# A four-layer graph network on one Trainium2 core: the last group of graphs in two halves, HN as one VectorE product, another order of the steps, and TensorE's identity transposes left out

## The chip, the core and the metric

The kernel runs on one core of one Trainium2 chip. The metric is the device time in microseconds of one execution. One execution was taken by the hardware profiler; its engines are TensorE (PE, with its weight loads PEld), VectorE (DVE), ScalarE (ACT), GpSimd (POOL) and SyncE (SP), which only issues transfers here.

## What is computed

128 graphs of 128 nodes with 128 features each, in float32, and one adjacency matrix per graph. Four layers follow each other, each as `h = relu(layernorm(x)); x = x + layer(h, adj)`:

```python
# layer 0: normalized adjacency
adj_norm = deg_inv_sqrt[:, :, None] * (adj + eye) * deg_inv_sqrt[:, None, :]
out = einsum('bnm,bmo->bno', adj_norm, h @ W) + b
# layer 1: convolutions of 1 and 17 taps, messages, and a GRU cell
x_conv = relu(bn(conv17(relu(bn(conv1(h))))) + h)
x_nmp  = (exp(-dist(s)) * adj) @ relu(h @ w_msg.T + b_msg)     # s = h @ w_se.T + b_se
out    = gru([x_conv, x_nmp], h)
# layer 2: masked attention with three weights: left, diagonal, right
att = softmax(h @ h.T / sqrt(128)) * adj, normalized by row
ctx = triu(att) @ (h @ Wl.T + bl) + diag(att) * (h @ Ws.T + bs) + tril(att) @ (h @ Wr.T + br)
out = relu(layernorm(ctx) * ln_w + ln_b)
# layer 3: gated
f_hom = norm * (adj @ (norm * (h @ theta)));  gate = sigmoid(h @ W_t + b_t)
out = elu(gate * f_hom + (1 - gate) * (h @ W_h))
```

## The kernel before

The 128 graphs are worked in 32 groups of four (G = 4); a tile of a group holds nodes or features on the 128 partitions and 4 x 128 columns. Products that need more than the fast form of TensorE are made of a high and a low part each, in three passes (`mm3`). Each layer is cut into small steps, one function each, which belong to one engine: `gruH`, `gruN` and `gruX` are the nine, nine and nine passes of the GRU's products on TensorE, `cv0`, `conv2`, `cv5` and `cvM` those of the wide convolution, `dist` the product behind the exponentials, `hlA` and `hlB` the products of layer 2 for graphs 0 and 1 and for 2 and 3, `ctx_` the attention, `h3T`, `g3`, `hg`, `fhom` those of layer 3, with `h1T`, `h2T`, `h3T`, `gruT` and `sT` as transposes of data.

Five groups are in flight. `one_step(t)` has, for each engine, a list written out by hand in which group t (called a) does layer 0, t-1 (b) and t-2 (c) layer 1 and the beginning of layer 2, t-3 (d) layer 2 and t-4 (e) layer 3. A `head` and a `tail`, also written out, fill and empty this pipeline. All loops are unrolled, so an engine works its list strictly in order. The steps wait for each other by counting semaphores alone: `a_hn3` counts the groups for which ScalarE has written HN, for instance. Every buffer is reused, and many waits protect a buffer or one of the eight PSUM banks: `gruH` (lines 1600 to 1615) writes bank 3, which `hlA` of the group before used, and so waits for `v_hleA` and `v_deA`, the VectorE steps that read it.

The steps that the prediction speaks of: `hleA` and `hleB` (HLR, line 1206, bias onto the three products of layer 2), `deA` and `deB` (DE, line 1211, masked exponentials), `ni` (Q, lines 1181 and 1183) behind ScalarE's tanh `r` (line 750), `dh` (DH), `x1` (X, line 1098, the sum after layer 0) and its statistics `bn1` (ST, MV, NM, lines 1064 to 1072), `h2L` (H2WL, line 1119), `h1L` (H1L, line 1114), `x3` (X3M, line 1279), `out_` (lines 1306 and 1311), `diag` (DG, line 1232). On GpSimd `rs1` to `rs4` make a power of the variance (line 459 and 496), `dl` and `di` multiply DE with the masks (DL, DR, EE), `hsd` the diagonal product, `cd` the differences for the convolution, `lnw` and `lnb` the affine part of layer 2's norm.

HN, the input of `g3`, is relu(layernorm(x)) times the degree norm. ScalarE writes XH3 = relu(x * RS + NR) and then HN = relu(x * SC3 + BI3) with four activations each, and GpSimd makes SC3 and BI3 in `rs3`:

```python
def hn3(g):
    p = g.slot % 2
    act.wait_ge(p_rs[3], g.n + 1)
    affine(HN, X3M[:, p], SC3[:, p], BI3[:, p], ACT.Relu).then_inc(a_hn3, 1)
```

Only in the last group VectorE makes HN, by `hn_v`, as XH3 times the norm. TensorE also has steps without a result, transposes of the identity into a spare bank, 72 in the head and 94 in the tail:

```python
def warm(spare, count):
    for _ in range(count):
        nc.tensor.transpose(PS[:, spare, 0:N], ident, ident)
```

## Time and profile before

| | us |
|---|---|
| median of 3 runs | 1079.91 (1077.05 to 1080.17) |
| the profiled execution | 1078.36 |
| its span, first to last instruction | 1076.6 |
| busy: TensorE / VectorE / ScalarE / GpSimd | 1016.2 / 941.8 / 785.7 / 666.5 |
| mean granted clock of TensorE, share of full speed | 0.991 |

The span is 1.8 us shorter than the profiled execution. Busy shares are means over head, middle and tail; the middle, where five groups are in flight, is the part from about 100 to 990 us.

### The profile page before, as it was taken

To read this page: it belongs to the slowest core of one execution; us is meant where nothing else is said; L and a number is where in the kernel's file an instruction comes from. 1 tells how busy PE (TensorE), PEld (TensorE's weight loads), DVE (VectorE), ACT (ScalarE), POOL (GpSimd) and SP (SyncE) were. 2 spreads that over 40 slices of the span, in tenths; PEclk is the share of its full clock that TensorE was granted. 3 is DMA by queue.
4 is the path that set the end of the run, shared out by engine and by line. 5 is a ranking of instruction groups with operands and counts; after the bars stand their busy time and mean duration, and the time that the engine had idled before them with its cause. 6 is when DMAs were issued, how large, how long until landed. Compare 5 with 4: busy or idle time off the path is not lost.

```text
span 1076.6 us, 21462 instructions
## 1 busy us (share of the span) xinstructions
PE 1016.2 (94%) x7046; PEld 926.8 (86%) x7046; DVE 941.8 (87%) x3150; ACT 785.7 (73%) x1955; POOL 666.5 (62%) x1022
## 2 busy tenths in 40 slices
PE   5999999999999999999999999999999999999974
PEld 5888999888889888889988888998888898888864
DVE  5778999999999999999999999999999999998775
ACT  4566877777777777778777777777777777777653
POOL 6655666666666666666666566666666666666431
PEclk9999999999999999999999999999999999999988
DMA  6100111110111111011111001111101111100000
GB/s 201 31 20 1 30 40 40 41 40 9 33 41 40 40 41 40 1 40 40 41 40 41 23 18 40 40 40 40 40 7 34 41 40 40 40 21 11 11 10 20
DMA packets 69277, 37.95 MB, mean 35 GB/s; under 512 B 2352, under 2 KB 68528, under 8 KB 69168
## 3 DMA queue, kind: packets, MB, share of 16 engines
q1 hardware_dynamic: 69168, 36.59, 11.7%
q8 instruction: 57, 0.93, 0.4%
q14 instruction: 52, 0.43, 0.1%
HBM read 28.19 MB, written 8.39 MB: 34 GB/s over the span
## 4 chain that ended last, share of the span: by engine, by line
PE 63%; DVE 20%; ACT 9%; issue 5%; POOL 3%; DMA 0%; DVEq 0%; SPq 0%; POOLq 0%
PE banks L1563 14%; PE banks L1565 12%; PE banks L1564 12%; PE banks L1575 7%; PE banks L1569 4%; DVE ST L1064 3%; DVE X L1098 3%; PE banks L1774 3%; ACT LRT L725 3%; PE banks L1775 3%; DVE OUT L1311 2%; PE banks L1599 2%; DVE banks L1306 2%; DVE HLR L1206 2%; ACT H2WH L767 1%
## 5 line engine op out<-in xcount | busy, mean ns | idle before, releaser
L1563 PE MATMUL banks<-SH,WHI 128*128 128x256 f32 x576 | 174.1, 302 | 1.5 <-DVE SL L1109 1.5
L1565 PE MATMUL banks<-SH,WLO 128*128 128x256 f32 x576 | 164.3, 285 | 0.0
L1564 PE MATMUL banks<-SL,WHI 128*128 128x256 f32 x576 | 164.1, 285 | 0.0
L668 ACT ACTIVATE XH<-X,NR,RS 128x128 f32<-128x128 f32 x256 | 105.4, 484 | 18.9 <-POOL NR L461 18.5
L1563 PEld LDWEIGHTS banks<-SH,WHI 128*128 128x128 f32 x576 | 108.9, 189 | 2.3 <-issue 2.1
L457 POOL TENSOR_TENSOR VE<-MV,EPS 128x4 f32<-128x4 f32 x96 | 19.3, 201 | 147.9 <-DVE NM L1072 147.9
L1564 PEld LDWEIGHTS banks<-SL,WHI 128*128 128x128 f32 x576 | 109.2, 190 | 0.2
L1565 PEld LDWEIGHTS banks<-SH,WLO 128*128 128x128 f32 x576 | 108.7, 189 | 0.0
L459 POOL TENSOR_TENSOR RS<-VE,MHALF 128x4 f32<-128x4 f32 x96 | 97.5, 1015 | 7.5
L1064 DVE BATCH_NORM_STATS2 ST<-X 128x6 f32<-128x128 f32 x384 | 83.4, 280 | 2.1
L1563 PE MATMUL banks<-SH,SUMH 128*128 128x256 f32 x256 | 75.7, 296 | 0.0
L1564 PE MATMUL banks<-SL,SUMH 128*128 128x256 f32 x256 | 73.4, 287 | 0.0
L1565 PE MATMUL banks<-SH,SUML 128*128 128x256 f32 x256 | 73.3, 286 | 0.0
L445 POOL TENSOR_TENSOR DN<-PW,MHALF 128x12 f32<-128x12 f32 (+1 forms) x32 | 71.4, 2231 | 2.5
L536 POOL TENSOR_TENSOR HSD<-HLR,DG 128x512 f32<-128x512 f32 x31 | 32.3, 1042 | 63.0 <-DVE DG L1232 63.0
L668 ACT ACTIVATE HP<-X,BI,SC 128x128 f32<-128x128 f32 x128 | 52.8, 483 | 23.0 <-POOL BI L451 22.9
L1563 PE MATMUL banks<-H1H,WHI 128*128 128x512 f32 x128 | 55.3, 432 | 13.7 <-DVE DE L1211 12.4
L1569 PE MATMUL banks<-EYE,XH 128*128 128x128 f32 x384 | 57.9, 274 | 10.0 <-ACT XH L668 10.0
L704 ACT ACTIVATE C<-banks,CW 128x512 f32<-128x512 f32 x32 | 24.9, 778 | 58.0 <-PE banks L1565 58.0
L1569 PEld LDWEIGHTS banks<-EYE,XH 128*128 128x128 f32 x384 | 46.3, 140 | 19.3 <-ACT XH L668 11.5
L1206 DVE TENSOR_TENSOR HLR<-banks,ROWV 128x768 f32<-128x768 f32 x64 | 60.7, 949 | 0.5 <-ACT banks L773 0.5
L668 ACT ACTIVATE XH<-X3M,NR,RS 128x128 f32<-128x128 f32 x128 | 52.8, 483 | 10.1 <-POOL BI L482 10.1
(197 smaller groups left out, 3758.1 us busy)
## 6 DMA issues: line engine op xcount, KB each, us to landing
X<-in_x SPq DMA_DIRECT2D x32, 256.0 KB, 4.3
ADJ<-in_adj SPq DMA_DIRECT2D x32, 256.0 KB, 4.5
ADJT<-in_adjT SPq DMA_DIRECT2D x32, 256.0 KB, 3.1
out<-OUT SPq DMA_DIRECT2D x32, 256.0 KB, 3.3
X<-in_split_w SPq DMA_DIRECT2D x1, 512.0 KB, 5.4
WSTAGE<-in_split_w SPq DMA_DIRECT2D x1, 512.0 KB, 6.2
X3M<-in_split_w SPq DMA_DIRECT2D x1, 512.0 KB, 7.0
OUT<-in_split_w SPq DMA_DIRECT2D x1, 512.0 KB, 7.8
```

Of the source, the lines that this page charges most:

```text
L445: pp.tensor_tensor(DN[:, s, own], PW[:, p, own], MHALF[:, own], ALU.pow).then_inc(p_pw[0], 1)
L459: pp.tensor_tensor(RS[k][:, p], VE[k][:, p], MHALF[:, 0:4], ALU.pow).then_inc(p_pw[k], 1)
L536: pp.tensor_tensor(HSD[:], HLR[:, :, 1, 0:D], per_graph(DG[:, g.slot % 2]), ALU.mult).then_inc(p_hsd, 1)
L668: last = aa(dst[:, j], src[:, j], func, scale=scale[:, j:j + 1], bias=bias[:, j:j + 1])
L725: aa(LRT[rows, j], bank("sT")[rows, 1], ACT.Copy)
L1064: last = vv.bn_stats(ST[k][:, j], src[:, j])
L1206: return vv.tensor_tensor(HLR[:, 2 * half:2 * half + 2, :, 0:D], pair_banks(half)[:, D:7 * D].rearrange("p (g w n) -> p g w n", g=2, w=3), ...
L1563: mm(o, wh, hi, start=start, stop=False)
L1564: mm(o, wh, lo, start=False, stop=False)
L1565: return mm(o, wl, hi, start=False, stop=stop)
L1569: last = nc.tensor.transpose(bank(name)[:, j], src[:, j], ident)
L1575: last = mm(bank(name)[:, j], left(j), right(j), start=True, stop=True)
```

## The change

Four things change together.

The last group (number 31) runs from the GRU's tanh on as two half groups, graphs 0 and 1 and graphs 2 and 3. `Group` gets the bounds of its graphs, `half(0)` and `half(1)` are two such groups with numbers 31 and 32, every step from there on works on `g.own`, and the halves have PSUM banks of their own (`LAST`, `LAST_CTX`). The output of the last group is stored in two transfers.

```diff
+LAST = ({"gruT": 3}, {"gruT": 0, "h2T": 0, "h3T": 0, "g3": 0, "fhom": 0, "ex": 2})
+LAST_CTX = (3, 6)
...
+class Group(namedtuple("Group", "n slot turn first_graph end_graph")):
...
+def half(k):
+    return Group(GROUPS - 1 + k, (GROUPS - 1) % ROUND, (GROUPS - 1) // ROUND, 2 * k, 2 * k + 2)
...
-                sp.dma_start(out_d[g.n], OUT[:, g.slot % 2]).then_inc(out_stored[g.slot], 16)
+                sp.dma_start(out_d[g.at][:, g.own], OUT[:, g.slot % 2, g.own]).then_inc(out_stored[g.slot], 16)
...
-                    pe.wait_ge(a_z, g.n + 3)
-                if g.has(-2):
-                    pe.wait_ge(v_ni, g.n + 3)
+                    halves = 1 if nth(g.n + 2).last else 0
+                    pe.wait_ge(a_z, g.n + 3 + halves)
+                    pe.wait_ge(v_ni, g.n + 3 + halves)
```

HN becomes in every group a product of VectorE; ScalarE's `hn3` and GpSimd's SC3 and BI3 go. A new wait keeps `xh3` from overwriting XH3 before VectorE has read it.

```diff
             def rs3(g):
-
-                p = g.slot % 2
-                rstd(3, g)
-                pp.tensor_tensor(SC3[:, p], RS[3][:, p], DN[:, g.slot, 8:12], ALU.mult).then_inc(p_sc3, 1)
-                pool.wait_ge(p_sc3, g.n + 1)
-                pp.tensor_tensor(BI3[:, p], NM[3][:, p], SC3[:, p], ALU.mult).then_inc(p_rs[3], 1)
+                rstd(3, g).then_inc(p_rs[3], 1)
...
             def xh3(g):
                 p = g.slot % 2
+                if g.has(1):
+                    act.wait_ge(v_hn, g.at)
                 act.wait_ge(p_rs[3], g.n + 1)
...
-            def hn3(g):
...
-                affine(HN, X3M[:, p], SC3[:, p], BI3[:, p], ACT.Relu).then_inc(a_hn3, 1)
...
+            def hn(g):
+                dve.wait_ge(a_xh3, g.n + 1)
+                vv.tensor_tensor(HN[:, g.own], XH3[:, g.own], per_graph(DN[:, g.slot, 8:12])[:, g.own],
+                                 ALU.mult).then_inc(v_hn, 1)
```

All identity transposes of TensorE go.

```diff
             pe.wait_ge(eye_in, 16)
-            warm(2, 16)
             pe.wait_ge(weights_in, 48)
...
                 u0(nth(0))
                 y0(nth(0))
-                warm(2, 30)
                 h1T(nth(0))
-                warm(2, 10)
...
+                h3T(half(0))
+                h3T(half(1))
+                g3(half(0))
+                pe.wait_ge(v_out0, 31)
+                pe.wait_ge(v_out, 31)
+                hg(half(0))
+                g3(half(1))
+                fhom(half(0))
+                fhom(half(1))
+                hg(half(1))
```

And head, regular step and tail have another order on TensorE, VectorE, ScalarE and GpSimd. In the regular step TensorE has `gruT` of c ahead of `dist` of b (behind it before), and `y0` of a between two parts of the convolution, ahead of `h2T`:

```diff
                 conv2(b, 1)
+                gruT(c)
                 dist(b)
-                gruT(c)
                 cvM(b)
                 u0(a)
                 conv2(b, 2)
+                y0(a)
                 conv2(b, 3)
                 h2T(c)
-                y0(a)
                 nmp(b)
```

ScalarE has `exp` of b ahead of `hp` of a, `u0e` ahead of `xh2` and `h3H` behind `xcH`; GpSimd has `di` ahead of `dl`, `adji` ahead of `lnw`, and `xb` right behind `rs3`. In the head VectorE's `x1` and `bn1` of group 1 come ahead of `xm` of group 0 and no longer behind it.

VectorE's regular step, from the end of the statistics of X3M to the masked exponentials, before (X is X1 in the source, the first ST that of `bn1`):

```order
L1072 SCALAR_TENSOR_TENSOR NM<-ST,NM 128x4
L1119 TENSOR_TENSOR H2WL<-banks,H2WH 128x2x2x128
L1098 SCALAR_TENSOR_TENSOR X<-banks,DN,XB 128x128 x4
L1064 BN_STATS ST<-X 128x6 x4
L1068 TENSOR_SCALAR NM<-ST 128x4
L1070 BN_AGGR MV<-ST 128x2 x4
L1072 SCALAR_TENSOR_TENSOR NM<-ST,NM 128x4
L1156 TENSOR_TENSOR NML<-banks,NMH 128x512
L1306 SCALAR_TENSOR_TENSOR banks<-banks,X3M 128x512
L1311 SCALAR_TENSOR_TENSOR OUT<-FH,banks 128x512
L1206 TENSOR_TENSOR HLR<-banks,ROWV 128x6x128
L1211 TENSOR_TENSOR DE<-banks,ADJT 128x256 x2
```

and now:

```order
L1142 SCALAR_TENSOR_TENSOR X<-banks,DN,XB 128x128 x4
L1163 TENSOR_TENSOR H2WL<-banks,H2WH 128x2x2x128
L1384 SCALAR_TENSOR_TENSOR banks<-banks,X3M 128x512
L1390 SCALAR_TENSOR_TENSOR OUT<-FH,banks 128x512
L1107 BN_STATS ST<-X 128x6 x4
L1111 TENSOR_SCALAR NM<-ST 128x4
L1113 BN_AGGR MV<-ST 128x2 x4
L1115 SCALAR_TENSOR_TENSOR NM<-ST,NM 128x4
L1201 TENSOR_TENSOR NML<-banks,NMH 128x512
L1273 TENSOR_TENSOR DE<-banks,ADJT 128x256
L1268 TENSOR_TENSOR HLR<-banks,ROWV 128x6x128
```

X went ahead of H2WL, the two products of `out_` between X and its statistics, and the first DE ahead of HLR.

VectorE further on in the same step, from the second HLR on, before:

```order
L1206 TENSOR_TENSOR HLR<-banks,ROWV 128x6x128
L1288 TENSOR_TENSOR H3L<-banks,H3H 128x512
L1174 SCALAR_TENSOR_TENSOR XCL<-banks,XCH 128x2x256
L1114 TENSOR_TENSOR H1L<-banks,H1H 128x512
L1080 TENSOR_REDUCE DEG<-ADJ 128x4
L1082 TENSOR_SCALAR ZD<-DEG 128x4
L1083 TENSOR_SCALAR KEEP<-DEG 128x4
L1084 TENSOR_SCALAR PW<-DEG 128x4
L1086 SCALAR_TENSOR_TENSOR PW<-DEG,ZD 128x4
L1232 TENSOR_REDUCE DG<-EE 128x4
L1064 BN_STATS ST<-X 128x6 x4
```

and now:

```order
L1268 TENSOR_TENSOR HLR<-banks,ROWV 128x6x128
L1294 TENSOR_REDUCE DG<-EE 128x4
L1219 SCALAR_TENSOR_TENSOR XCL<-banks,XCH 128x2x256
L1363 TENSOR_TENSOR H3L<-banks,H3H 128x512
L1158 TENSOR_TENSOR H1L<-banks,H1H 128x512
L1124 TENSOR_REDUCE DEG<-ADJ 128x4
L1126 TENSOR_SCALAR ZD<-DEG 128x4
L1127 TENSOR_SCALAR KEEP<-DEG 128x4
L1128 TENSOR_SCALAR PW<-DEG 128x4
L1130 SCALAR_TENSOR_TENSOR PW<-DEG,ZD 128x4
L1358 TENSOR_TENSOR HN<-XH,DN 128x512
L1107 BN_STATS ST<-X 128x6 x4
```

DG went from behind H1L to ahead of it, and HN is new behind it.

TensorE's end, from `fhom` of group 30 on, before (L1558 are the identity transposes, XH is XH3, the rows L1816 to L1818 are the first three of twelve passes of `hg`; `fhom` of the last group follows behind these):

```order
L1558 MATMUL banks<-EYE 128x128 x40
L1569 MATMUL banks<-EYE,XH 128x128 x4
L1558 MATMUL banks<-EYE 128x128 x6
L1575 MATMUL banks<-ADJT,HN 128x128 x4
L1816 MATMUL banks<-WHI,H3H 128x256
L1817 MATMUL banks<-WLO,H3H 128x256
L1818 MATMUL banks<-WHI,H3L 128x256
```

and now (`hg` has six passes for a half):

```order
L1674 MATMUL banks<-THETA,G3T 128x128 x4
L1668 MATMUL banks<-EYE,XH 128x128 x4
L1674 MATMUL banks<-ADJT,HN 128x128 x2
L1913 MATMUL banks<-WHI,H3H 128x256
L1914 MATMUL banks<-WLO,H3H 128x256
L1915 MATMUL banks<-WHI,H3L 128x256
```

The identity transposes are gone, both halves' `h3T` stand together, and `hg` of the first half stands between the two `g3`; `fhom` of both halves follows, and `hg` of the second is last.

## Rows read from the trace of the kernel before

**Rows 1.** The page: busy time of each engine, and the chain that ended last.

```profile
PE 1016.2 (94%) x7046; PEld 926.8 (86%) x7046; DVE 941.8 (87%) x3150; ACT 785.7 (73%) x1955; POOL 666.5 (62%) x1022
...
PE 63%; DVE 20%; ACT 9%; issue 5%; POOL 3%; DMA 0%; DVEq 0%; SPq 0%; POOLq 0%
```

**Rows 2.** Waits from 180 to 900 us: in total, times, longest.

```profile
DVE H1L L1114 <- ACT H1T L693: 26.6, 23, 1.3
...
PE banks L1563 <- DVE DE L1211: 11.1, 23, 0.6
...
DVE X3M L1279 <- POOL CH L549: 9.6, 23, 0.4
PE banks L1671 <- ACT LRT L726: 8.6, 22, 0.4
```

**Rows 3.** Timeline of TensorE, one period: start, duration, count [idle before].

```profile
494.79 0.50 PE L1671 MATMUL banks<-LRT 128*128 128x512 f32 x1 [0.39 <-ACT LRT L726]
...
509.10 0.28 PE L1565 MATMUL banks<-SH,WLO 128*128 128x256 f32 x1
509.89 0.47 PE L1563 MATMUL banks<-H1H,WHI 128*128 128x512 f32 x1 [0.50 <-DVE DE L1211]
...
526.45 0.50 PE L1671 MATMUL banks<-LRT 128*128 128x512 f32 x1 [0.39 <-ACT LRT L726]
```

**Rows 4.** Timeline of VectorE in the same period.

```profile
503.02 0.13 DVE L1072 SCALAR_TENSOR_TENSOR NM<-ST,NM 128x4 f32<-128x4 f32 x1
503.24 0.69 DVE L1119 TENSOR_TENSOR H2WL<-banks,H2WH 128x512 fp32r<-128x512 f32 x1
503.85 1.12 DVE L1098 SCALAR_TENSOR_TENSOR X<-banks,DN,XB 128x128 f32<-128x128 f32 x4
505.00 0.87 DVE L1064 BATCH_NORM_STATS2 ST<-X 128x6 f32<-128x128 f32 x4
...
520.27 0.69 DVE L1181 SCALAR_TENSOR_TENSOR Q<-banks,Q 128x512 f32<-128x512 f32 x1 [0.29 <-ACT banks L750]
```

**Rows 5.** Timeline of ScalarE in the same period.

```profile
516.30 1.64 ACT L668 ACTIVATE HN<-X3M,BI,SC 128x128 f32<-128x128 f32 x4
```

**Rows 6.** Groups by line, whole span: busy us, mean ns of one.

```profile
L459 POOL TENSOR_TENSOR RS<-VE,MHALF 128x4 f32<-128x4 f32 x96 | 97.5, 1015 | 7.5
...
L1211 DVE TENSOR_TENSOR DE<-banks,ADJT 128x256 f32<-128x256 f32 x64 | 24.3, 415 | 1.3 <-ACT banks L773 1.3
...
L1558 PE MATMUL banks<-EYE 128*128 128x128 f32 x166 | 23.0, 298 | 6.9 <-DMA EYE<-in_eye 6.9
...
L1272 DVE TENSOR_TENSOR HN<-XH,DN 128x512 f32<-128x512 f32 x1 | 0.7, 693 | 0.3 <-ACT XH L668 0.3
```

**Rows 7.** Timelines of VectorE and GpSimd in the tail, two products beside each other.

```profile
1042.69 1.12 DVE L1257 TENSOR_TENSOR DL<-DE,EYE 128x512 f32<-128x512 f32 x1
...
1041.99 1.27 POOL L529 TENSOR_TENSOR EE<-DE,EYE 128x512 f32<-128x512 f32 x1 [0.92 <-DVE DE L1211]
```

**Rows 8.** Timelines of the last group: first tanh, last OUT, last `g3`.

```profile
1023.20 0.66 ACT L750 ACTIVATE banks<-banks,CG 128x512 f32<-128x512 f32 x1 [1.75 <-PE banks L1565]
...
1073.10 0.69 DVE L1311 SCALAR_TENSOR_TENSOR OUT<-FH,banks 128x512 f32<-128x512 f32 x1
...
1063.47 1.86 PE L1575 MATMUL banks<-ADJT,HN 128*128 128x128 f32 x8 [0.18 <-issue]
```

**Rows 9.** Timeline of TensorE in the head.

```profile
6.92 3.59 PE L1558 MATMUL banks<-EYE 128*128 128x128 f32 x16 [6.92 <-DMA EYE<-in_eye]
11.97 1.13 PE L1575 MATMUL banks<-ADJI,HP 128*128 128x128 f32 x8 [1.46 <-ACT HP L668]
13.78 2.08 PE L1575 MATMUL banks<-W,UT 128*128 128x128 f32 x8 [0.69 <-ACT UT L684]
15.65 4.16 PE L1558 MATMUL banks<-EYE 128*128 128x128 f32 x30
```

**Rows 10.** A stretch of the tail: busy us of each engine, PEclk, DMA share, GB/s.

```profile
1060.00:1065.00 5.00, 3.60 (x17) 3.23 (x18) 2.17 (x4) 1.76 (x5) 0.00 (x0) 0.66 0.17 52
```

More of the change, by code:

```diff
@@ L111, in whole, with bank, context @@
             return PS[:, BANKS[name], :]
-        def bank(name):
-            return whole(name).rearrange("p (g n) -> p g n", n=N)
+        def bank(name, g=None):
+            b = LAST[g.second].get(name, BANKS[name]) if g is not None and g.last else BANKS[name]
+            return PS[:, b, :].rearrange("p (g n) -> p g n", n=N)
+        def context(g):
+            if g.last:
+                return PS[:, LAST_CTX[g.second], :].rearrange("p (g n) -> p g n", n=256)[:, :, 0:D + 1]
+            return pair_wide("ctx", D + 1)
         def pair_wide(name, w):
@@ L374, in one_step @@
                     later_weights()
-                elif g is not None and (not isinstance(turn, int) or turn * ROUND + step + 1 < GROUPS):
+                elif g is not None and turn * ROUND + step + 1 < GROUPS:
                     load(g)
-                if d is not None:
+                if d is not None and d.last:
+                    store(half(0))
+                    store(half(1))
+                elif d is not None:
                     store(d)
@@ L527, in di @@
             def di(g):
-                pool.wait_ge(v_de, g.n + 1)
-                pp.tensor_tensor(EE[:], DE[:], mask(0), ALU.mult).then_inc(p_di, 1)
+                if g.last and not g.second:
+                    pool.wait_ge(v_deA, g.at + 1)
+                else:
+                    pool.wait_ge(v_de, g.at + 1)
+                pp.tensor_tensor(EE[:, g.own], DE[:, g.own], mask(0)[:, g.own], ALU.mult).then_inc(p_di, 1)
             def hsd(g):
@@ L1062, in stats @@
                 p = g.slot % 2
-                for j in range(G):
+                for j in g.graphs:
                     last = vv.bn_stats(ST[k][:, j], src[:, j])
@@ L1118, in h2L @@
                 dve.wait_ge(a_h2H, g.n + 1)
-                vv.tensor_tensor(h2_of(H2WL), by_pair(bank("h2T")), h2_of(H2WH).bitcast(F32), ALU.subtract).then_inc(v_h2L, 1)
+                vv.tensor_tensor(h2_of(H2WL, g), by_pair(bank("h2T", g)[:, g.own]), h2_of(H2WH, g).bitcast(F32),
+                                 ALU.subtract).then_inc(v_h2L, 1)
             def at(g):
@@ L1260, in hsd_v @@
             def hsd_v(g):
                 dve.wait_ge(v_diag, g.n + 1)
-                vv.tensor_tensor(HSD[:], HLR[:, :, 1, 0:D], per_graph(DG[:, g.slot % 2]), ALU.mult).then_inc(v_hsd, 1)
+                if g.second:
+                    dve.wait_ge(v_hleB, g.at + 1)
+                else:
+                    dve.wait_ge(v_hleA, g.at + 1)
+                vv.tensor_tensor(HSD[:, g.own], HLR[:, g.own, 1, 0:D], per_graph(DG[:, g.slot % 2])[:, g.own],
+                                 ALU.mult).then_inc(v_hsd, 1)
@@ L1468, in tail @@
                 x2(nth(29))
+                mix(nth(27))
                 bn2(nth(29))
[L1470 removed]
+                out_(nth(27))
                 at(nth(30))
@@ L1541, in tail @@
                 mix(nth(30))
+                hn(half(0))
+                h3L(half(0))
                 out_(nth(30))
-                hn_v(nth(31))
-                h3L(nth(31))
-                gp(nth(31))
-                mix(nth(31))
-                out_(nth(31))
+                hn(half(1))
+                h3L(half(1))
+                gp(half(0))
+                gp(half(1))
+                mix(half(0))
+                mix(half(1))
+                out_(half(0))
+                out_(half(1))
@@ L1553, in _ @@
             mm = nc.tensor.matmul
-            def warm(spare, count):
-                for _ in range(count):
-                    nc.tensor.transpose(PS[:, spare, 0:N], ident, ident)
             def mm3(o, weight, hi, lo, start, stop):
@@ L1565, in mm3, with transposes, products @@
                 return mm(o, wl, hi, start=False, stop=stop)
-            def transposes(name, src):
-                for j in range(G):
-                    last = nc.tensor.transpose(bank(name)[:, j], src[:, j], ident)
-                return last
-            def products(name, left, right):
-                for j in range(G):
-                    last = mm(bank(name)[:, j], left(j), right(j), start=True, stop=True)
+            def transposes(g, name, src):
+                for j in g.graphs:
+                    last = nc.tensor.transpose(bank(name, g)[:, j], src[:, j], ident)
+                return last
+            def products(g, name, left, right):
+                for j in g.graphs:
+                    last = mm(bank(name, g)[:, j], left(j), right(j), start=True, stop=True)
                 return last
@@ L1657, in h1T @@
                 pe.wait_ge(a_xh1, g.n + 1)
-                transposes("h1T", XH1).then_inc(pe_h1T, 1)
+                transposes(g, "h1T", XH1).then_inc(pe_h1T, 1)
             def sT(g):
```

677 lines of the change are left out of this document (366 added, 311 removed).

## The prediction

> **What bounds the kernel now.** I read the page first. TensorE is busy 94% of the span and VectorE 87%, and the chain that ended last is 63% TensorE, 20% VectorE and 9% ScalarE [rows 1]. Then the waits of the regular middle: once in each of 23 groups TensorE stands 0.5 us in front of `gruH` until VectorE has made DE, and 0.4 us in front of `dist` until ScalarE has copied LRT [rows 2]. The timeline of TensorE gives the period: `dist` starts at 494.79 and again at 526.45 us, 31.66 us apart [rows 3]. VectorE stands longer than TensorE: 1.2 us before H1L, 0.4 us before X3M, 0.3 us before Q [rows 2, 4].
>
> The question for any reordering is which of these waits lie on the cycle that sets 31.66. I follow the cycle backwards. `gruH` (509.89) waits for DE and HLR, the last of an unbroken run of VectorE work that began at Q (520.27 of the period before, 488.6 in this one). Q waits for a tanh of ScalarE, and that for the end of `gruX`, which follows `gruH` on TensorE without a gap. So the cycle is: `gruH` to Q 10.4 us, then 21.3 us of VectorE from Q to HLR and DE [rows 3, 4]. In that run only the 0.4 us before X3M is a wait. The 1.2 us before H1L lie outside it, and so does the LRT wait: shortened, it only lengthens the wait at `gruH`.
>
> **Part 1, HN as one VectorE product.** ScalarE loses four activations a group, 1.64 us [rows 5], GpSimd two products of 0.2 us. Neither stands on the cycle, so I count nothing for them; the work that hides them is the VectorE run. VectorE gains one 128x512 product: 0.69 us alone, 0.60 us in a row of others (the next one starts before it has ended, as the 0.61 from H2WL to X shows) [rows 4, 6]. The new order puts it between H1L and Q, and takes DG, 0.6 us as well, out of that stretch to the place before H1L, where VectorE stood 1.2 us. So the stretch from H1L to Q keeps its length, and the price is 0. It has 0.3 us to spare. Ends of this cost: 0, and 0.60 us a group if that cover is gone, 16 us over the 26 regular groups.
>
> A product of two SBUF operands can cost more: the product DL, of HN's shape, took 1.12 us from 1042.69 on, where HN took 0.69, and GpSimd's EE ran beside it from 1041.99 to 1043.26 [rows 6, 7]. HN would meet the same only if GpSimd were at work. By the distances in the regular group I place HN at about 515.3 and GpSimd's HSD, which comes earlier by the earlier DG, at 513.8 to 514.8, its CD not before 516.2, so I take 0. The Trainium skill (SBUF — State Buffer, Who interferes with whom) has it that a VectorE instruction with two SBUF inputs and a GpSimd instruction that reads SBUF exclude each other, and that the later one waits for the whole of the first. The trace agrees: DL ended 0.55 us after EE. By that rule a HN that met GpSimd's HSD in full would cost up to 1.0 us more a group, which is in the second rival's place and beyond its price.
>
> **Part 2, the new order of the middle.** On VectorE X (`x1`) comes before H2WL, and `out_` between them and the statistics of `bn1`; DE comes before HLR. On the cycle this takes away two small stalls: H2WL starts 0.09 us after NM's end at 503.15, and ST starts 0.03 us after X's end, where independent instructions overlap by 0.09. Together 0.2 us a group [rows 4]. The X3M wait stays: between `bn2` and `x3` GpSimd still has `rs2` and `lnb` to do and VectorE the same work. On TensorE `gruT` goes ahead of `dist`, and DH, for which `gruT` waits, is ready at the same time as LRT: nothing. `y0` and thus `h2T` move by 0.9 us; H2WL is then ready 0.2 us ahead of `hlA`, so nothing, but it is the tightest place: gone, it costs TensorE some tenths, of which 0.5 us are absorbed at `gruH`. ScalarE's `exp` before `hp` delays the gate by some 0.3 us, which the X3M wait absorbs. Sum: -0.2 us in 26 groups, -5 us. Ends: the two waits of TensorE gone, 0.50 and 0.39 us, with the restart of the weight loads (0.50 becomes 0.67: the pass before `gruH` starts at 509.10, and passes of that kind follow each other by 0.12) [rows 3], 1.2 us a group, -32 us; the HN on the cycle, +16.
>
> **Part 3, the last group in halves.** In the profile its chain runs from the tanh at 1023.20 to the end of OUT, 1073.79: 50.6 us [rows 8]. Half of a 128x512 step costs 0.42 instead of 0.69 us (DE, 128x256, against HN) [rows 6]. The chain has 24 such steps, 17 of VectorE and 7 of ScalarE: 6.5 us. Three times four activations, 1.64 us like those of HN [rows 5], become two: 2.4 us, and the four of FH, shorter ones, 0.5. Three sets of statistics lose half of ST's 0.87 and a little of the aggregation, 0.5 each, 1.6 in all [rows 4]. That is 11.0 us for a half that nothing hinders. Given back: GpSimd's power takes 1.0 us [rows 6], I assume for two columns too, and with its two neighbours 1.6; the second half comes some 0.9 us behind the first, so it queues there three times for 0.7, 2.1 us; the new order puts `gp` of group 29 (two products of 0.60) before X of the last group and `lnb` of group 30 (a GpSimd product, 1.3 us [rows 7]) between the halves' `rs2`, 2.5 us. What is left is 6.4 us. The transfer of half an output may save a tenth or two; I count none. Ends: 0, where the second half waits for the first everywhere, and 11.
>
> **Part 4, the identity transposes left out.** The 166 of them [rows 6] ran in TensorE's idle time, so their own time is worth nothing; what they held up is the clock. In the head the first 16 took 3.59 us, 224 ns each, the eight passes of `u0` behind them 1.13 us, and the same number in `y0` 2.08 us after a pause; the 30 that follow took 139 ns each on average [rows 9]. So transposes alone brought the clock from 1.2 to 2.4 GHz. Without them `u0`, `h1T`, `conv1` and `msg` run at 1.2 GHz, up to 0.9 us each where all of it is on the chain: 0.9 + 0.3 + 0.7 + 0.9 less 0.3 that GpSimd's constants hide, 2.5 us; and the first of the convolution passes too, at the price of the first 16 transposes at the slower level, half of 3.6, 1.8 us. The new order of the head gives back about 1 us, since `x1` of group 1 no longer follows two other steps. Head: +3 us, ends 0 and +5. In the tail the transposes held the clock only in part: the last `g3` took 1.86 us with six of them ahead, and the granted clock of 1060 to 1065 was 0.66 [rows 8, 10]. New at 1.2 GHz are the two `hl` of the last group: six passes of 512 columns stand before the first half's exponentials, 0.2 us more each (512 columns are 0.21 us at 2.4 GHz), 1.2 us. With some 0.2 for the last `fhom`, +1.4 us; ends 0 and +5.
>
> The Trainium skill (TensorE: Matmul & The Clock Gate, Part 4: PE-mode transpose) says that transposes do not count as TensorE work for the clock. By it the removed ones did nothing and this part costs 0. The head here speaks against it, by the drop from 224 ns to an average of 139 and the fast `u0`.
>
> **Sum.** The profiled execution took 1078.36 us (span 1076.6). -5 for the middle, +3 for the head, -6.4 +1.4 = -5 for the tail: 1071.4. The median of the runs shown is 1079.91, 1.55 above the profiled execution; set off by that, 1073.
>
> **Rivals.**
> One: **TensorE's two waits close.** The reordering brings `gruH` and `dist` to their inputs in time, and TensorE becomes the only bound: 0.6 to 1.2 us in 26 groups, 16 to 32 us, against my 5. For it: TensorE is at 94%, and 1.2 us of the period is all that is between. Against: the VectorE run from Q to DE keeps its work. Time 1073 - 11 to - 27, middle 1054.
> Two: **HN lands on the cycle**, in the stretch from H1L to Q on VectorE. It decides as soon as the stretch grows by over 0.3 us, by the later end of H1T or a collision with GpSimd's CD or HSD. Price 0.6 us a group and no order gain, 16 + 5 us: 1094. Against it: DG leaves that stretch.
> Three: **the clock eats the tail's gain.** With no transposes TensorE runs at 1.2 GHz through `ctx_`, `hg`, `g3` and `fhom` of the last two groups, twelve passes of `hg` then standing between the halves' `g3`, and ScalarE's `ch` of the second half waits behind `g3e`. Tail +1 in place of -5, head +5 in place of +3: 1081; with no gain in the middle 1086.
> Four: **the transposes did nothing.** The stages around them are short enough that TensorE reaches 2.4 GHz by its own work as soon as it did with them; for it speak the slow `y0` and `g3` although transposes stood ahead, against it the fast `u0` [rows 8, 9]. No price of the clock, 4.4 us less, the 1 us of the order in the head being in the sum already: 1073 - 4.4 = 1069. The rule of the page on transposes named above comes to the same.
>
> **How the numbers follow.** A measurement of this kernel tells 0.3%, 3.2 us, from no change. My case 0.40 (1066 to 1079 by its own ends, so a fifth of it is within 0.3%); the first rival 0.14; the second 0.13; the third 0.23, half of it within 0.3%; the fourth 0.10. Faster: 0.32 + 0.14 + 0.10 + 0.03 = 0.59. Same 0.19. Slower: 0.13 + 0.09 = 0.22. The range runs from 1056, which leaves half of the first rival out, to 1087, which leaves the second out.
>
> **What would show it.** Right: `dist` of neighbouring groups 31.4 to 31.5 us apart; VectorE's wait for H1T about 0.5 us; TensorE's wait at `gruH` 0.3; `cv0` of group 0 four us later than before; from the first tanh of the last group to the last OUT 45 to 46 us; `hl` of the last group at 1.2 GHz. Wrong: a period of 31.0 or less (rival one), of 32 or more with a long HN (rival two), a tail of 50 us (rival three), a fast first `conv1` (rival four).

## The result, and the profile after

The changed kernel takes 1066.41 us (median of 4 runs, 1065.38 to 1067.32), the kernel before 1079.63 beside it (4 runs, 1077.05 to 1080.17): ratio 0.9882, 95% interval 0.9863 to 0.9901. It is 1.2% faster, inside the forecast range of 1056 to 1087, and 6.6 us below the forecast 1073. (That range is 31 us wide, and no change at all would have been inside it too.) The profiled execution took 1065.38 us with a span of 1063.6, against 1078.36 and 1076.6 [rows 1].

Busy times and the chain that ended last, from the page of the kernel after:

```profile
PE 1008.6 (95%) x6880; PEld 909.4 (86%) x6880; DVE 961.2 (90%) x3212; ACT 739.0 (69%) x1839; POOL 658.9 (62%) x970
PE 77%; DVE 14%; ACT 3%; issue 2%; POOL 2%; DMA 0%; SPq 0%; DVEq 0%; POOLq 0%; ACTq 0%
```

VectorE went up from 87% to 90%, ScalarE down from 73% to 69%, and the chain is now 77% TensorE where it was 63%. Of the waits of the regular middle, 180 to 900 us (us in total, times, longest), some of TensorE's and VectorE's:

```profile
PEld banks L1668 <- DVE NML L1201: 10.1, 23, 0.5
...
DVE H1L L1158 <- ACT H1T L726: 10.0, 23, 0.5
...
DVE Q L1226 <- ACT banks L783: 8.6, 23, 0.4
...
PE banks L1662 <- DVE SL L1153: 3.6, 23, 0.2
...
DVE X3M L1349 <- POOL CH L580: 0.9, 6, 0.2
```

Compared with [rows 2]: the two waits of TensorE, 0.5 us at `gruH` and 0.4 us at `dist`, are gone from the list. H1T is waited for 0.4 us instead of 1.2, and the wait for GpSimd's CH (X3M) nearly vanished. New are small gaps of TensorE: `h3T` behind NML, `gruT` behind DH, `cv0` behind SL (VectorE now has the small products of `s` ahead of SL, an exchange that the lists above do not show and that no run varied). On TensorE's timeline (start, duration in us) of one period:

```profile
495.04 0.66 PE L1668 MATMUL banks<-EYE,DH 128*128 128x128 f32 x4
495.46 0.50 PE L1770 MATMUL banks<-LRT 128*128 128x512 f32 x1
...
509.57 0.28 PE L1664 MATMUL banks<-SH,WLO 128*128 128x256 f32 x1
509.81 0.47 PE L1662 MATMUL banks<-H1H,WHI 128*128 128x512 f32 x1
```

Passes of 256 columns follow each other by 0.12 us, so `gruT` at 495.04, with the pass before it at 494.80, starts 0.12 us late, `dist` at once behind it, and `gruH` at 509.81 again 0.12 us late. The starts of `c1` on ScalarE, one per group, give the periods: from group 5 to group 28 in 23 steps 31.66 us before and 31.30 us after. (This is the measure of all periods below.) VectorE's rows, from Q to the place where its order changed, and on to the next Q:

```profile
488.91 0.69 DVE L1226 SCALAR_TENSOR_TENSOR Q<-banks,Q 128x512 f32<-128x512 f32 x1 [0.37 <-ACT banks L783]
...
501.31 0.69 DVE L1349 SCALAR_TENSOR_TENSOR X3M<-CH,X 128x512 f32<-128x512 f32 x1
...
503.31 0.13 DVE L1115 SCALAR_TENSOR_TENSOR NM<-ST,NM 128x4 f32<-128x4 f32 x1
503.36 1.12 DVE L1142 SCALAR_TENSOR_TENSOR X<-banks,DN,XB 128x128 f32<-128x128 f32 x4
504.40 0.68 DVE L1163 TENSOR_TENSOR H2WL<-banks,H2WH 128x512 fp32r<-128x512 f32 x1
...
508.32 0.41 DVE L1273 TENSOR_TENSOR DE<-banks,ADJT 128x256 f32<-128x256 f32 x1
508.65 0.95 DVE L1268 TENSOR_TENSOR HLR<-banks,ROWV 128x768 f32<-128x768 f32 x1
...
515.34 0.68 DVE L1358 TENSOR_TENSOR HN<-XH,DN 128x512 f32<-128x512 f32 x1
...
520.18 0.69 DVE L1226 SCALAR_TENSOR_TENSOR Q<-banks,Q 128x512 f32<-128x512 f32 x1 [0.38 <-ACT banks L783]
```

Two rows of the kernel before belong beside them, X3M of VectorE and H2WH of ScalarE, which H2WL needs:

```profile
501.02 0.69 DVE L1279 SCALAR_TENSOR_TENSOR X3M<-CH,X 128x512 f32<-128x512 f32 x1 [0.42 <-POOL CH L549]
```
```profile
502.61 0.60 ACT L767 ACTIVATE H2WH<-banks 128x512 fp32r<-128x512 f32 x1 [0.70 <-PE banks L1569]
```

X starts 0.05 us behind the start of NM at 503.31, where H2WL of before came 0.22 us behind it. That was a wait: ScalarE's H2WH ended at 503.21, and H2WL started at 503.24. From X to what follows it 1.04 us against 1.15 [rows 4]. The first HLR, the last that `gruH` waits for now, ends at 509.60, and `gruH` starts 0.21 us later, where it was 0.28 us behind DE. HN stands at 515.34 with 0.68 us, where the prediction put it, and GpSimd's HSD (513.77 to 514.80) and CD (from 516.40) lie on both sides of it, as forecast.

The ends. First the head, then the last group, TensorE and then the other engines (its first tanh, two powers of GpSimd for two columns, the last OUT):

```profile
12.10 2.05 PE L1674 MATMUL banks<-ADJI,HP 128*128 128x128 f32 x8 [12.10 <-ACT HP L701]
```
```profile
52.08 0.78 ACT L737 ACTIVATE C<-banks,CW 128x512 f32<-128x512 f32 x1 [1.39 <-PE banks L1664]
```
```profile
1028.70 0.80 PE L1838 MATMUL banks<-H2WH 128*128 128x512 f32 x1 [0.93 <-DVE H2WL L1163]
...
1032.98 0.50 PE L1838 MATMUL banks<-H2WH 128*128 128x512 f32 x1 [0.93 <-DVE H2WL L1163]
...
1051.22 1.06 PE L1674 MATMUL banks<-ADJT,HN 128*128 128x128 f32 x4
```
```profile
1017.24 0.84 ACT L791 ACTIVATE MSG<-banks,CG 128x256 f32<-128x256 f32 x2 [5.37 <-PE banks L1664]
```
```profile
1025.14 0.69 POOL L490 TENSOR_TENSOR RS<-VE,MHALF 128x2 f32<-128x2 f32 x1
...
1027.56 1.06 POOL L490 TENSOR_TENSOR RS<-VE,MHALF 128x2 f32<-128x2 f32 x1
```
```profile
1060.82 0.42 DVE L1390 SCALAR_TENSOR_TENSOR OUT<-FH,banks 128x256 f32<-128x256 f32 x1
```

The same by stretches of the tail, the granted clock being the number behind POOL's:

```profile
1026.00:1032.00 6.00, 3.99 (x10) 2.56 (x10) 4.57 (x16) 2.63 (x6) 4.14 (x8) 0.50 0.00 0
1032.00:1040.00 8.00, 4.47 (x27) 3.38 (x26) 7.33 (x23) 3.73 (x14) 2.42 (x6) 0.95 0.11 36
1052.00:1057.00 5.00, 5.00 (x26) 4.93 (x24) 1.16 (x3) 2.23 (x7) 0.00 (x0) 0.53 0.17 52
```

`u0` takes 2.05 us instead of 1.13, `hl` of the first half runs at 1.2 GHz (clock 0.50), `hl` of the second half and both `ctx_` at 2.4 (the second row of the stretches, clock 0.95), the last `g3` and `fhom` mostly at 1.2 (0.53). In the head the level is read from durations: the granted clock reads 1.00 from 12 to 30 us there, while the eight products of `u0` take as long as those of `y0` in the kernel before, 2.08 us at a granted 0.50 (14 to 17 us). The span's 13.0 us by stages, each from a row of both kernels (the first from `c1` at 52.08 above and this row of the kernel before):

```profile
48.43 0.78 ACT L704 ACTIVATE C<-banks,CW 128x512 f32<-128x512 f32 x1 [1.84 <-PE banks L1565]
```

| stage | before | after | difference |
|---|---|---|---|
| start to `c1` of group 1 | 48.43 | 52.08 | +3.65 |
| from there to the first tanh of the last group | 974.77 | 965.16 | -9.6 |
| that tanh to the end of OUT | 50.6 | 44.0 | -6.6 |
| end of OUT to the span's end | 2.8 | 2.4 | -0.4 |

### The profile page after: what moved, and what is told of

Read it like the earlier page. It is cut to its first block, busy times and chain, and to the rows that moved or that the text cites. A ratio compares the mean times of both kernels' runs of the same rounds, so it can differ in the third digit from the quotient of the medians.

```text
span 1063.6 us, 21098 instructions
## 1 busy us (share of the span) xinstructions
PE 1008.6 (95%) x6880; PEld 909.4 (86%) x6880; DVE 961.2 (90%) x3212; ACT 739.0 (69%) x1839; POOL 658.9 (62%) x970
## 4 chain that ended last, share of the span: by engine, by line
PE 77%; DVE 14%; ACT 3%; issue 2%; POOL 2%; DMA 0%; SPq 0%; DVEq 0%; POOLq 0%; ACTq 0%
PE banks L1662 17%; PE banks L1664 15%; PE banks L1663 15%; PE banks L1674 8%; PE banks L1668 6%; PE banks L1838 3%; PE banks L1839 3%; PE banks L1840 3%; PE banks L1875 3%; PE banks L1874 3%; DVE SL L1153 2%; DVE Q L1226 2%; DVE banks L1228 2%; ACT banks L783 2%; DVE SL L1152 1%
## 5 line engine op out<-in xcount | busy, mean ns | idle before, releaser
L1662 PE MATMUL banks<-SH,WHI 128*128 128x256 f32 x576 | 178.6, 310 | 6.0 <-DVE SL L1153 6.0
L488 POOL TENSOR_TENSOR VE<-MV,EPS 128x4 f32<-128x4 f32 (+1 forms) x98 | 19.9, 203 | 144.5 <-DVE NM L1115 144.5
L490 POOL TENSOR_TENSOR RS<-VE,MHALF 128x4 f32<-128x4 f32 (+1 forms) x98 | 98.8, 1008 | 7.7
L1668 PE MATMUL banks<-EYE,XH 128*128 128x128 f32 x384 | 61.3, 282 | 16.9 <-ACT XH L701 16.3
L1113 DVE BATCH_NORM_AGGREGATE MV<-ST 128x2 f32<-128x6 f32 x640 | 59.5, 153 | 0.0
L560 POOL TENSOR_TENSOR EE<-DE,EYE 128x512 f32<-128x512 f32 (+1 forms) x33 | 42.6, 1292 | 25.4 <-DVE DE L1273 25.4
```

The source lines that it names most:

```text
L490: pp.tensor_tensor(RS[k][:, p, g.own], VE[k][:, p, g.own], MHALF[:, g.own], ALU.pow).then_inc(p_pw[k], 1)
L560: pp.tensor_tensor(EE[:, g.own], DE[:, g.own], mask(0)[:, g.own], ALU.mult).then_inc(p_di, 1)
L1113: vv.bn_aggr(MV[k][:, p, j], ST[k][:, j])
L1662: mm(o, wh, hi, start=start, stop=False)
L1668: last = nc.tensor.transpose(bank(name, g)[:, j], src[:, j], ident)
```

## The experiments

All are on the same two kernels. Runs 2 to 7 ask what made the middle's 0.36 us a group (26 times: 9.4 us), 8 and 9 what HN costs and whether VectorE still binds, 1 and 10 what the identity transposes are worth, 11 and 12 what is left in the tail.

**1. The kernel before, no identity transposes.** Edit: the helper `warm` issues nothing.

> The kernel before with all 166 identity transposes left out and nothing else. My theory (they held TensorE's clock up): the eight passes of u0 take about 2.05 us in place of 1.13, conv1, msg and the first convolution passes run at 0.43 us for 512 columns, group 0's C comes about 2 us and group 1's C 3 to 4 us later than before, the two hl of the last group run at 1.2 GHz; in all 4 to 5.4 us slower than the kernel before, the period of the middle unchanged at 31.66 us. Rival (the transposes did nothing): total within 0.5 us of the kernel before, u0 still 1.1 us.

Measured: 1085.36 us, ratio 1.006 (1.0043 to 1.0076), span 1083.5, 6.9 us more. The first `u0` and the last group's first `hl`:

```profile
12.02 2.04 PE L1574 MATMUL banks<-ADJI,HP 128*128 128x128 f32 x8 [12.02 <-ACT HP L668]
...
1040.76 0.79 PE L1738 MATMUL banks<-H2WH 128*128 128x512 f32 x1 [1.41 <-DVE H2WL L1119]
```

`c1` of group 1 comes at 52.0 instead of 48.4 us (+3.6), the period stays (31.66), and from the first tanh of the last group to the last OUT it takes 53.9 instead of 50.6 us (+3.3). So the transposes were worth 6.9 us between the two profiled executions, and 6.1 by the medians (1085.36 against 1079.28); the interval of the ratio is 4.6 to 8.2 us. That is more than the 4 to 5.4 expected; `c1` came as expected, so the difference is in the tail.

**2 and 3. The kernel before with VectorE's new order alone.**

```
 bn3(d)
-h2L(c)
 x1(a)
+h2L(c)
+out_(e)
 bn1(a)
 nmL(b)
-out_(e)
```

Run 3 has `deA` ahead of `hleA` as well.

> The kernel before with one change in VectorE's regular order: x1 ahead of h2L, and out_ ahead of bn1. My theory (the period is the run of VectorE from Q to DE, and the place behind bn3's last NM and the place behind X are stalls in it): the period goes from 31.66 to 31.38 us (0.17 from the start behind NM, 0.11 from X to its follower), 7 us in all. My prediction's own sizes would give 31.46. Rival (TensorE's new order closed the gruH wait and VectorE's order did nothing): 31.66 and no change of the total. Second rival (VectorE's time saved is lost at the waits for GpSimd's CH or for H1T): a longer wait at X3M or Q and 31.5 to 31.66.

> As the run before it, and with deA ahead of hleA, as the changed kernel has it. My theory: another 0.07 to 0.1 us a group, since gruH waits for both and its release comes sooner behind HLR's end than behind a DE's: period 31.27 to 31.31, 9 to 10 us less than the kernel before. Rival (the order of the two doesn't matter, the rest of the 0.39 comes from TensorE's order): same period as the run before it.

Measured: 1081.58 us, ratio 1.0027 (1.0009 to 1.0045), period 31.78; and 1081.45, 1.0026 (1.0010 to 1.0042), 31.73. My theory fell: neither is faster. The waits of run 2 (same stretch) show why:

```profile
DVE X L1098 <- PE banks L1575: 8.3, 23, 0.4
...
PE banks L1569 <- DVE NML L1156: 5.5, 23, 0.3
```

`x1` now stands 0.36 us a group for `y0`, and NML, pushed back by `out_`, is late for `h3T`; the wait at `gruH` is closed, the one at `dist` (8.6 us in the same list) is not. The two stalls of 0.28 us together were saved and more than paid back: 31.66 - 0.28 + 0.36 = 31.74, against 31.78 measured. The 0.05 us between runs 2 and 3 is small: kernels with the same middle (the changed one, runs 8, 10, 11, 12) lie between 31.30 and 31.33.

**4. The changed kernel with VectorE's old order** at these three places (the reverse of the edit above, with `deA` behind `hleA`; its other exchanges, DG and the products of `s`, stay as changed).

> The changed kernel with VectorE's old order in the regular steps at these three places (h2L ahead of x1, bn1 and nmL ahead of out_, hleA ahead of deA), all else as changed, HN on VectorE too. My theory: the period returns to 31.6 to 31.66 us, the total rises by 8.5 to 10 us over the changed kernel, to about 1075, and TensorE stands about 0.5 us before gruH again. Rival (TensorE's new order made the gain): period stays 31.27 to 31.35 and the total within 2 us of the changed kernel.

Measured: 1104.66 us, ratio 1.0237 (1.0209 to 1.0266), period 32.78, 38 us over the changed kernel where I expected 10:

```profile
PE banks L1662 <- DVE DE L1273: 30.7, 22, 1.5
...
DVE H2WL L1163 <- ACT H2WH L808: 20.6, 22, 1.0
```

With `y0` ahead of `conv2(3)` on TensorE, `h2T` is 0.9 us later, and `h2L` ahead of `x1` stands 0.94 us for it; TensorE then stands 1.4 us before `gruH`. The direction was as I said; the size, 1.48 us a group, shows what I had overlooked: the places of `x1` and `h2L` belong to those of `y0` and `h2T`. H2WH, nearly in time in the kernel before, now comes 0.8 us later after Q, and `x1` in front of `h2L` is the work that covers it.

**5 and 6. The changed kernel with one piece of TensorE's old order.** Edits: `dist(b)` ahead of `gruT(c)`; and `conv2(b, 3)`, `h2T(c)` ahead of `y0(a)`.

> The changed kernel with one thing put back in TensorE's regular order: dist ahead of gruT. Reading of the trace of the changed kernel: LRT is ready at 495.40 us and dist starts at 495.46, with the four transposes of gruT in the 0.4 us before it. Theory now (TensorE's own work and its small waits set the period, the four transposes fill the wait for LRT): TensorE stands 0.4 us before dist again, the period goes from 31.30 to 31.6 to 31.7 us, 8 to 10 us in all. Rival, my prediction's (a wait of TensorE there only shortens the one before gruH, the period is VectorE's run): period 31.30 to 31.35.

> The changed kernel with the other thing put back in TensorE's regular order: y0 behind conv2(3) and h2T, VectorE's order left as changed. From the two runs with only VectorE's order changed, where x1 then stood 0.36 us for y0 and the period was 31.73 to 31.78: the wait of X for y0 comes back, 0.3 to 0.4 us, and the period goes to 31.6 to 31.75 us, 8 to 12 us in all. Rival (y0's place doesn't matter, x1 finds another moment): period 31.30 to 31.35.

Measured: 1076.15 us, ratio 0.9968 (0.9956 to 0.9980), period 31.70; and 1082.31, 1.0032 (1.0020 to 1.0045), 31.93. Two waits of run 5, one of run 6:

```profile
PE banks L1770 <- ACT LRT L759: 9.0, 23, 0.4
...
DVE X L1258 <- PE banks L1668: 5.4, 22, 0.3
```
```profile
DVE X L1142 <- PE banks L1674: 12.4, 23, 0.7
```

The period of run 5 is as the new theory said, and the 0.4 us before `dist` are back: swapping four transposes with `dist` alone costs 0.40 us a group, as much as the middle gained. But TensorE's stop does not set this period by itself. `gruT`, now behind `dist`, starts 6.88 us after Q instead of 6.13, and VectorE's X behind it (the second wait; L1258, the sum after the GRU) starts 0.33 us later. Through the norm, `h2T` and ScalarE's H2WH this makes H2WL 0.41 us later, and `gruH` 0.43. In the kernel before `gruT` stood behind `dist` too, at 6.52, and X did not wait. What differs is LRT: it is ready 6.13 us after Q in the kernel before and 6.50 in the changed one. That goes with the later SL: `cv0` and `sT`, ahead of LRT, come 0.3 and 0.4 us later as well, but no run took the exchange of `s` and SL back.

Run 6 costs 0.63, as much as expected or a little more: `x1` waits 0.54 us for `y0` and starts 0.61 us later after Q, and `gruH` starts 0.63 us later.

**7. The kernel before with both engines' orders** (the edits of 3, and the TensorE order of the changed kernel), HN still on ScalarE.

> The kernel before with the orders of both engines changed in the regular steps: on TensorE gruT ahead of dist, y0 ahead of conv2(3) and h2T; on VectorE x1 ahead of h2L, out_ ahead of bn1, deA ahead of hleA. HN stays on ScalarE, the last group whole, the identity transposes in place. Theory: the two orders belong together, and give the whole gain of the middle: period 31.30 to 31.40 us, total 6 to 10 us below the kernel before. Rival (HN's move off ScalarE makes part of it, since ScalarE's 1.6 us delay LRT, the gate or H2WH): period 31.5 or more.

Measured: 1101.39 us, ratio 1.0204 (1.0173 to 1.0234), period 32.50. The theory fell, that the orders of TensorE and VectorE give the gain together. The rival's number (31.5 or more) was met, but not for its reason:

```profile
PE banks L1575 <- ACT UT L684: 22.0, 22, 1.0
...
DVE H2WL L1119 <- ACT H2WH L767: 22.8, 22, 1.0
```

`y0` now waits 1.0 us for UT. In the old order ScalarE evicts `u0` behind the four activations of `xh2`; the change puts `u0e` ahead of them. With `y0` late, `h2T` and H2WH are late too. I take it that the order of a third engine is needed; the kernel before with all three orders, or with GpSimd's as well, was not run. This also is no evidence on HN, which run 8 is.

**8. The changed kernel with HN on ScalarE** (all groups but the last; GpSimd's two products too).

```
-    if g.has(1):
-        act.wait_ge(v_hn, g.at)
...
+def hn3(g):
+    p = g.slot % 2
+    act.wait_ge(p_rs[3], g.n + 1)
+    affine(g, HN, X3M[:, p], SC3[:, p], BI3[:, p], ACT.Relu).then_inc(v_hn, 1)
...
 c1(b)
+hn3(e)
...
-hn(e)
```

> The changed kernel with HN of all groups but the last made by four activations of ScalarE and two products of GpSimd again, placed behind the first activation of C as before. Theory (HN costs and gives nothing in either place): period 31.30 to 31.35 us, total within 2 us of the changed kernel. Rival one (VectorE's 0.6 us had been a price): the period falls, 31.0 to 31.2. Rival two (ScalarE's 1.64 us had been a price, on the way of SH, LRT or the gate): period 31.5 or more, 5 us slower or worse.

Measured: 1067.19 us, ratio 0.9887 (0.9867 to 0.9907), period 31.30. HN's place is worth nothing in the middle. VectorE's 0.6 us turn into waiting: it stands 0.67 us at Q instead of 0.37, and 0.24 us at DEN, where it did not stand before.

```profile
DVE Q L1241 <- ACT banks L789: 15.4, 23, 0.7
...
DVE DEN L1320 <- PE banks L1884: 5.6, 23, 0.2
```

**9. A spare product in VectorE's run.** Edit, in the regular steps, into a tile no longer used:

```
 bn3(d)
+vv.tensor_tensor(WSTAGE[:, 0], WSTAGE[:, 1], row("L3_gnn_b_t"), ALU.mult)
 x1(a)
```

> The changed kernel with one spare product of HN's shape (128x512, two SBUF operands, into a tile that nobody reads any more) in VectorE's regular steps, behind bn3 and ahead of x1, 26 times. It adds work that the reference doesn't want. Theory A (VectorE's run from Q to gruH still sets the period, TensorE's small gaps are its deliveries): 0.6 us a group, period 31.8 to 31.9, 13 to 16 us in all, with the wait before gruH or NML back at 0.5 us. Theory B (TensorE's own order is the bound now and VectorE has slack): period 31.30 to 31.45.

Measured: 1082.08 us, ratio 1.0026 (1.0014 to 1.0038), period 31.88: 0.58 us a group for a product that takes 0.60 in a row of others. What VectorE does between Q and `gruH` still counts in full, and this is the price the second rival had named.

```profile
477.89 0.68 DVE L1362 TENSOR_TENSOR WSTAGE<-WSTAGE,ROWV 128x512 f32<-128x512 f32 x1
```

**10. The changed kernel with identity transposes at both ends**: in the head as before, in the tail into bank 7.

```
+warm(2, 16)
...
 u0(nth(0))
 y0(nth(0))
+warm(2, 30)
...
 gruT(half(1))
+warm(7, 30)
 h2T(half(0))
+warm(7, 8)
...
 fhom(nth(30))
+warm(7, 12)
 h3T(half(0))
+warm(7, 20)
 h3T(half(1))
```

> The changed kernel with identity transposes again: in the head the same 72 at the same places, in the tail 70 of them into bank 7 (30 ahead of the first half's h2T, 8 ahead of hlA, 12 and 20 ahead of the halves' h3T). Theory (they hold the clock up): u0 about 1.1 us again, C of group 1 about 3.5 us earlier, hlA of the last group at 0.23 a pass in place of 0.43, last g3, hg and fhom faster by 1.5 to 2 us in all; total 4 to 7 us below the changed kernel, 1060 to 1062. Rival (transposes do nothing for the clock, or the tail has slack there): total within 1 us of the changed kernel.

Measured: 1060.26 us, ratio 0.9818 (0.9805 to 0.9830), 6.2 us below the changed kernel by the medians. The spans of the two profiled executions lie 5.1 us apart: `c1` of group 1 at 49.8 instead of 52.1 us (2.2 us, where 3.5 was expected; `u0` took 1.40 us, not 1.1), the first tanh of the last group to the last OUT 41.2 instead of 44.0 us.

```profile
12.06 1.40 PE L1678 MATMUL banks<-ADJI,HP 128*128 128x128 f32 x8 [0.18 <-ACT HP L701]
...
1026.13 0.50 PE L1842 MATMUL banks<-H2WH 128*128 128x512 f32 x1
...
1048.24 0.61 PE L1678 MATMUL banks<-ADJT,HN 128*128 128x128 f32 x4
```

**11 and 12. The order of the tail.** Group 30's `gp` (1.2 us) stood on the chain between `x3` and `bn3` of the second half. Edit of 11 on top of 10, VectorE: `bn3(half(1)), gp(nth(30)), hn(half(0)), h3L(half(0)), mix(nth(30)), hn(half(1)), out_(nth(30)), h3L(half(1))`; ScalarE: `h3H(half(0)), gate(nth(30)), xh3(half(1)), ex(nth(30))`; TensorE: `g3(half(0)), fhom(half(0)), g3(half(1))`, then `hg`. Run 12 puts the second half's `h3L` ahead of `out_` and its `h3H` ahead of `ex`, with one wait more, of ScalarE's `fh` of the first half for `out_`.

> As the run before it, and the order of the tail altered: VectorE takes group 30's gp behind bn3 of the second half, ScalarE the second half's xh3 ahead of group 30's ex, TensorE the second half's g3 and the first half's fhom ahead of hg. In the changed kernel gp (1.2 us) stood on the chain between x3 and bn3 of the second half, and ex held xh3 back by another 0.5 us. Theory: 1 to 2 us less than the run before it. Rival (out_ of group 30, which frees the banks of hg, comes later by as much and takes the gain back): within 0.5 us of the run before it.

> As the tail-order run, and the second half's h3H goes ahead of group 30's ex on ScalarE and its h3L ahead of out_ on VectorE. In the tail-order run the second half's g3 waited for H3L until 1048.0, behind two products of out_, while TensorE's clock fell, and the 16 passes from g3 to the first hg then cost 0.21 us each. Theory: g3 of the second half starts 1.7 us earlier, hg of the first half about 1.2 us earlier, as soon as out_ of group 30 has ended, and at the fast clock; 1.5 to 2.5 us less than the tail-order run, about 1058. Rival (the clock falls anyway in the short waits between, or out_ is the bound): 0 to 0.7 us less.

Measured: 1060.46 us, ratio 0.9821 (0.9807 to 0.9835), no gain; and 1057.84, 0.9816 (0.9802 to 0.9830). In 11, then in 12:

```profile
1048.08 1.20 PE L1678 MATMUL banks<-ADJT,HN 128*128 128x128 f32 x4 [0.62 <-issue]
1048.93 0.56 PE L1917 MATMUL banks<-WHI,H3H 128*128 128x256 f32 x1
```
```profile
1046.77 0.61 PE L1680 MATMUL banks<-ADJT,HN 128*128 128x128 f32 x4
1047.49 0.36 PE L1919 MATMUL banks<-WHI,H3H 128*128 128x256 f32 x1
```

In 11 TensorE stood until the second half's H3L was there (it ended at 1047.98, `g3` started at 1048.08), the granted clock was 1.00 from 1044 to 1048 us and 0.51 from 1048 to 1051, and the passes of `hg` then followed each other by 0.21 us instead of 0.12. In 12 they start 1.1 us earlier (1.2 expected), counted from the first tanh (1014.29 and 1013.95 us), at the fast clock, and from that tanh to the last OUT it takes 39.8 us (10: 41.2, 11: 42.0). The median of 12 is the lowest here, 8.6 us below the changed kernel. But its runs of the kernel before were faster too (1078.13 against 1079.73), and the ratios of 10, 11 and 12 can't be told apart; that 12's order is worth 1.5 us over 10 rests on the traces alone.

## Why the prediction was right or wrong

**What bounds the kernel.** The cycle that the prediction followed, from Q over VectorE to `gruH` and over TensorE back to Q, was the right one in every kernel here. From the starts of Q and of the first pass of `gruH` (medians over the groups from 180 to 900 us):

| kernel | period | Q to `gruH` | `gruH` to Q |
|---|---|---|---|
| before | 31.66 | 21.26 | 10.38 |
| run 2 | 31.78 | 21.40 | 10.38 |
| run 3 | 31.73 | 21.35 | 10.38 |
| run 7 | 32.50 | 22.12 | 10.38 |
| changed | 31.30 | 20.91 | 10.38 |
| run 4 | 32.78 | 22.38 | 10.39 |
| run 5 | 31.70 | 21.33 | 10.38 |
| run 6 | 31.93 | 21.53 | 10.38 |
| run 8 | 31.30 | 20.91 | 10.39 |
| run 9 | 31.88 | 21.51 | 10.38 |

TensorE's part never moved, and all that a run gained or lost is in the stretch from Q to `gruH`. The waits before `gruH` and `dist` were not a second bound. Closing them was worth nothing by itself; the wait for LRT lay outside the cycle, as the prediction had it for the kernel before. What it had wrong is where that stretch can be reached from. It called the 0.4 us before X3M the only wait in it, but H2WL also waited, 0.17 us, for ScalarE's H2WH; and it gave "nothing" to the places of `gruT` and `y0`, while a late `gruT` or `y0` makes the sum of VectorE behind it wait, `x2` or `x1`, both X in the rows (runs 2, 5, 6), and a late `h2T` makes H2WL wait (runs 4 and 7).

**Part 1, HN: 0.** Confirmed by run 8, with the same 31.30 us, and by the row of HN at 515.34. Its upper end, 0.6 us a group on the cycle, is what run 9 measured. Near the end, where the distances are others, two HN of the changed kernel did meet GpSimd. The longer one:

```profile
980.92 1.73 DVE L1358 TENSOR_TENSOR HN<-XH,DN 128x512 f32<-128x512 f32 x1
```
```profile
980.82 1.28 POOL L553 TENSOR_TENSOR DR<-DE,EYE 128x512 f32<-128x512 f32 x1
```

HN started 0.10 us after DR, took 1.73 us instead of 0.68, and ended 0.55 us after DR did: a collision in nearly its full length, at the 1.0 us more that the prediction had named for one. The next HN (1013.40, 1.15 us) ended 0.55 us after HSD (1012.96, 1.04 us). Both do as DL after EE [rows 7] and agree with the Trainium skill (SBUF — State Buffer, Who interferes with whom). Not every pair of rows shows it: a VectorE product of two SBUF operands (CH, 1044.60, 128x256) took its usual 0.43 us beside a power of GpSimd from 1044.56 to 1045.25.

**Part 2, the order: -5, measured -9.4** (0.36 us in 26 groups). The two stalls I named gave 0.17 and 0.11 instead of 0.2 together, the first being the wait for H2WH, which X now covers. DE ahead of HLR, to which I gave nothing, gave 0.07 more (`gruH` 0.21 instead of 0.28 us behind its last input; 0.05 between runs 2 and 3). That is nearly all of the 0.36, and this sum is the mis-sized term. By the same rows, Q to the start of NM took 14.41 us before and 14.40 now, NM to the end of `gruH`'s last input 6.59 and 6.29.

The reasons for "nothing" at `gruT` and at `y0` were wrong: undone alone they cost 0.40 and 0.63 us a group. They add no gain of their own, but without them the gain is lost. The forecast came out on the right side because the change moves all of these together; as a reading of each edit by itself it would have failed in runs 2 to 7, as my expectations for 2, 3 and 7 did, and those for 4 and 6 in the size. The wait at `gruH`, forecast at 0.3 us, is a gap of 0.12. The wait of X3M for GpSimd's CH was said to stay, and as a bound it did: X3M starts 12.41 us after Q before and 12.40 now, 0.03 us behind the end of CH both times. Only VectorE's idle time before it went, to work and to a new wait of 0.18 us for ScalarE's gate, which the prediction had seen coming.

**Part 3, the halves: -6.4.** Between the first tanh and the last OUT the tail without transposes went from 53.9 (run 1) to 44.0 us, -9.9; with them from 50.6 to 41.2 (run 10), -9.4. So the halves with their new order are worth 9 to 10 us of the ideal 11.0, not 6.4. The given-back 4.6 us were too much: GpSimd's power takes 0.69 us for two columns in four of six cases, not 1.0. The other two took 1.06 and 0.88 us; both started within 0.2 us after a VectorE instruction with two SBUF operands, and ended about 0.55 us after it did. And, as I read it, `lnb` of group 30 and `gp` of group 29 stood where the second half came late anyway. How much of it each of these two gave back was not tried; that `gp` of group 30 held the second half up is what run 12 suggests.

**Part 4, the transposes: head +3, tail +1.4.** Measured +3.65 in the head (+3.6 in run 1, so the new order of the head gave nothing of the 1 us that I counted), and +2.8 to +3.3 in the tail (run 10 against the changed kernel; run 1 against the kernel before). The tail's term was half of what it is: besides `hl` I had left out the `h3T`, `g3` and `hg` at the end. What I said of `hl` of both halves held for the first half alone. Of the signs that I named, `cv0` of group 0 came 2.3 us later and not four (29.98 and 32.29 us). This part costs 6 to 7 us, and it is the part of the change that makes it slower.

**Rivals.** One, TensorE's waits close and it becomes the only bound: they closed, but the period fell by 0.36 us and not by 0.6 to 1.2, since VectorE's run and not TensorE's work sets the period, and still counts in full (run 9). Two, HN on the cycle: no (31.30), its price right. Three, the clock eats the tail's gain: no; the head lost 3.65 us, between my 3 and its 5, `ctx_` ran at 2.4 GHz, and the tail gained 6.6 us where this rival had it lose 1. Four, the transposes did nothing: no, by runs 1 and 10.

**The sum.** Head +3.65 for +3, middle -9.4 for -5, tail -6.6 for -5, end of the span -0.4 for 0: with 0.2 that the steps beside the regular ones gained -13.0 in all, against -7. The direction was right. The gain of the middle was set too small by 4.4 us and that of the halves by 3 to 3.5, the price of the clock too small by 0.65 in the head and by 1.4 to 1.9 in the tail. That the errors partly cancel is luck.

## What to carry to other kernels

Follow one cycle through the engines and measure its parts in every variant: here one part stayed at 10.38 us in all ten kernels, and the other held every gain and loss. A wait off the cycle is worth nothing when closed, but whatever delays an input of the cycle costs in full, so a step can be worth nothing for what it gains and 0.4 to 0.6 us for what it prevents. A new order can only be judged with all its engines changed. A short gap may be a wait for another engine: compare the start with the end of each input. Where a change gains from several edits, undo each alone: here the identity transposes' removal cost 6 to 7 us inside a change that gained 13, and putting them back gave a kernel 19 us faster than the kernel before (run 10). In a tail of many short stages, TensorE's clock is worth looking up stage by stage.
